# Row roots of a last normalisation moved from GpSimd to ScalarE and VectorE, in a fused two-layer GNN

## The edit

The row root leaves GpSimd. ScalarE writes the square root of the variance to `deviation` (`row_deviation`), and VectorE takes its reciprocal and one Newton step in four dependent operations on 128 x 2 elements, ahead of `add_rows`. The rows of ScalarE's and VectorE's programs in which they stand are in the diff.

```diff
+        deviation = sb("deviation", [P, 2])
+        row_rstd = sb("row_rstd", [P, 2])
+        correction = sb("correction", [P, 2])
@@ GpSimd
-            def row_root(p):
-                pool.wait_ge(l_veps, p + 1)
-                wait(pool, l_out, p)
-                n = pair_rows(p)
-                pool.tensor_tensor(rstd[:, 0:n], veps[:, 0:n], minus_half[:, 0:n], ALU.pow).then_inc(l_rstd, 1)
@@ GpSimd, in the loop over chunks
-                    for p in range(NPT - 1):
-                        if c == ROWS_DONE[p]:
-                            if p == 0:
-                                pool.wait_ge(s_hrow1, NT)
-                            row_root(p)
-                for p in range(NPT):
-                    if p == NPT - 1 or ROWS_DONE[p] >= NCHUNK:
-                        row_root(p)
@@ ScalarE
+            def row_deviation(p):
+                n = pair_rows(p)
+                act.wait_ge(l_veps, p + 1)
+                wait(act, l_rstd, p)
+                act.activation(deviation[:, 0:n], veps[:, 0:n], ACT.Sqrt).then_inc(l_deviation, 1)
@@ ScalarE, in the loop over node tiles v
                     own_scale(v + 1)
+                    if v == 3:
+                        row_deviation(0)
+                    if v % 2 == 0 and v > 2:
+                        row_deviation(v // 2 - 1)
                     if v == NT - 2:
                         for h in range(2):
                             adjacency_out(v + 1, h)
                     relu_turned(v)
                 relu_rows(NPT - 2)
                 relu_turned(NT - 1)
+                row_deviation(NPT - 2)
                 relu_rows(NPT - 1)
+                row_deviation(NPT - 1)
@@ VectorE
+            def row_root(p):
+                n = pair_rows(p)
+                dve.wait_ge(l_deviation, p + 1)
+                wait(dve, l_out, p)
+                dve.reciprocal(row_rstd[:, 0:n], deviation[:, 0:n]).then_inc(l_newton, 1)
+                dve.wait_ge(l_newton, 3 * p + 1)
+                dve.scalar_tensor_tensor(out=correction[:, 0:n], in0=row_rstd[:, 0:n], scalar=-0.5, in1=veps[:, 0:n], op0=ALU.mult, op1=ALU.mult).then_inc(l_newton, 1)
+                dve.wait_ge(l_newton, 3 * p + 2)
+                dve.tensor_tensor(correction[:, 0:n], correction[:, 0:n], row_rstd[:, 0:n], ALU.mult).then_inc(l_newton, 1)
+                dve.wait_ge(l_newton, 3 * p + 3)
+                dve.scalar_tensor_tensor(out=row_rstd[:, 0:n], in0=correction[:, 0:n], scalar=1.5, in1=row_rstd[:, 0:n], op0=ALU.add, op1=ALU.mult).then_inc(l_rstd, 1)
             def add_rows(p):
+                row_root(p)
                 dve.wait_ge(l_rstd, p + 1)
...
-                    last = dve.scalar_tensor_tensor(out=f_o[p % 2][:, u, :], in0=f_q[p % 2][:, u, :], scalar=rstd[:, u:u + 1],
+                    last = dve.scalar_tensor_tensor(out=f_o[p % 2][:, u, :], in0=f_q[p % 2][:, u, :], scalar=row_rstd[:, u:u + 1],
                                                     in1=x_tile(p * 2 + u), op0=ALU.mult, op1=ALU.add)
```

More of the change, by code:

```diff
@@ L294, in gnn_kernel @@
         l_rT = sem("l_rT"); l_prod = sem("l_prod"); l_r = sem("l_r"); l_stats = sem("l_stats")
-        l_aggr = sem("l_aggr"); l_veps = sem("l_veps"); l_rstd = sem("l_rstd")
+        l_aggr = sem("l_aggr"); l_veps = sem("l_veps"); l_rstd = sem("l_rstd"); l_deviation = sem("l_deviation"); l_newton = sem("l_newton")
         l_q = sem("l_q"); l_out = sem("l_out")
@@ L915, in _ @@
                     relu_rows(p)
+                    row_deviation(p)
             act.nop()
```

## The program it belongs to

```python
h = jnp.maximum(_layernorm(x, axis=-1), 0.0)
x = x + _L0_gnn_ref(h, src, dst, edge_type_2, ...)      # first layer: gathers, messages, gates, MLP
h = jnp.maximum(_layernorm(x, axis=-1), 0.0)
x = x + _L1_gnn_ref(h, src, dst, edge_weight, ...)

def _L1_gnn_ref(feat_in, edge_row, edge_col, edge_val, W1, b1, W2, b2, eps, offset, scale):
    msg = edge_val[:, None] * feat_in[edge_col]
    aggr = jax.ops.segment_sum(msg, edge_row, num_segments=feat_in.shape[0])
    aggr = aggr + (1.0 + eps) * feat_in
    h = jnp.maximum(aggr @ W1 + b1, 0.0) @ W2 + b2
    h = jnp.maximum(h, 0.0)
    mean = jnp.mean(h, axis=1, keepdims=True)
    var = jnp.var(h, axis=1, keepdims=True) + 1e-10
    return (h - mean) * scale * jax.lax.rsqrt(var) + offset
```

## Baseline

| what | value |
|---|---|
| time, median of 3 | 1114.51 us (1112.21 to 1116.04) |
| profiled execution | 1114.97 us, span 1113.1 us |
| busy, share of the span | PE 87%, PEld 80%, DVE 57%, ACT 21%, POOL 70% |
| chain that ended last, by engine | POOL 57%, issue 19%, PE 18%, DVE 3%, DMA 2%, ACT 1% |
| chain, by line | gathers L628 31%, gathers L645 23%, row roots L614 1% |
| mean granted TensorE clock | 0.903 of full speed |

### Profiler output for the unedited kernel

The page is one execution under the profiler, slowest core; times in us unless marked ns, Lnnn a source line. Parts: engine busy times, 40 slices in busy tenths (PEclk is TensorE's granted clock), DMA queues, the critical chain, the costliest instruction groups (busy, mean ns, idle before and its releaser), DMA issues.

```text
span 1113.1 us, 19456 instructions
## 1 busy us (share of the span) xinstructions
PE 965.8 (87%) x6859; PEld 887.5 (80%) x6859; DVE 629.2 (57%) x1873; ACT 235.9 (21%) x703; POOL 781.7 (70%) x932
## 2 busy tenths in 40 slices
PE   7999799898999998898999898789878788886886
PEld 6888577788988898897898787679777677776776
DVE  3576425765556565475675345557546655555643
ACT  4555300122212122122121121212111111110111
POOL 4534377677777777777777777746777777777774
PEclk9999855798989898899898898889899998899998
DMA  6411233333433333333333333423333333333332
GB/s 202 127 57 53 79 106 102 88 108 105 115 105 108 111 105 108 111 106 113 108 107 111 108 105 107 122 81 95 111 112 113 111 104 112 112 111 113 109 105 80
DMA packets 61670, 118.18 MB, mean 106 GB/s; under 512 B 13765, under 2 KB 37962, under 8 KB 61578
## 3 DMA queue, kind: packets, MB, share of 16 engines
q0 software_dynamic: 35232, 96.25, 30.1%
q1 hardware_dynamic: 26154, 20.44, 5.9%
q10 hardware_dynamic: 192, 0.27, 0.1%
HBM read 103.88 MB, written 13.03 MB: 105 GB/s over the span
## 4 chain that ended last, share of the span: by engine, by line
POOL 57%; issue 19%; PE 18%; DVE 3%; DMA 2%; ACT 1%; SPq 1%; ACTq 0%; DVEq 0%; POOLq 0%
POOL msgs L628 31%; POOL msgs L645 23%; PE bank L1643 3%; PE bank L1534 3%; PE bank L1526 3%; PE bank L1780 2%; PE bank L1801 2%; POOL rstd L607 1%; POOL rstd L614 1%; PE bank L1716 1%; PE bank L1791 1%; PE bank L1715 1%; PE bank L1663 0%; PE bank L1814 0%; DVE ysum L1127 0%
## 5 line engine op out<-in xcount | busy, mean ns | idle before, releaser
L628 POOL DMA_INDIRECT msgs<-msg_table,gidx x416 | 400.9, 964 | 142.3 <-issue 123.4
L645 POOL DMA_INDIRECT msgs<-g_table,got_i x318 | 307.5, 967 | 108.8 <-issue 92.8
L1643 PE MATMUL bank<-oh,msgs 128*128 128x80 f32 x1664 | 238.6, 305 | 31.0 <-DMA msgs<-msg_table,gidx 30.9
L1643 PEld LDWEIGHTS bank<-oh,msgs 128*128 128x128 f32 x1664 | 229.3, 221 | 40.2 <-DMA msgs<-msg_table,gidx 29.6
L1780 PE MATMUL bank<-oh,msgs 128*128 128x128 f32 x1272 | 172.6, 286 | 61.4 <-DMA msgs<-g_table,got_i 55.1
L1780 PEld LDWEIGHTS bank<-oh,msgs 128*128 128x128 f32 x1272 | 158.0, 198 | 74.7 <-issue 52.9
L1320 DVE TENSOR_SCALAR oh<-bank,got_s,got_w 128x128 f32<-128x128 f32 x318 | 109.1, 403 | 80.1 <-PE bank L1780 79.9
L1165 DVE TENSOR_TENSOR aggT<-aggT,bank 128x160 f32 x52 | 16.6, 319 | 156.1 <-PE bank L1643 156.1
L1314 DVE TENSOR_SCALAR shared<-bank,near_dst 128x128 f32<-128x128 f32 x175 | 60.2, 344 | 68.1 <-PE bank L1791 67.7
L1801 PE MATMUL bank<-e_mem,shared 128*128 128x128 f32 x700 | 92.3, 295 | 3.9 <-DMA shared<-g_table 3.9
L1801 PEld LDWEIGHTS bank<-e_mem,shared 128*128 128x128 f32 x700 | 90.5, 212 | 4.2 <-issue 4.1
(11 more groups left out here) (278 smaller groups left out, 1207.3 us busy)
## 6 DMA issues: line engine op xcount, KB each, us to landing
msgs<-msg_table,gidx POOLq DMA_INDIRECT x416, 2.7
msg_table<-yrow SPq DMA_DIRECT2D x50, 128.0 KB, 1.7
msgs<-g_table,got_i POOLq DMA_INDIRECT x318, 2.7
g_table<-aggT SPq DMA_DIRECT2D x25, 128.0 KB, 2.3
out_dram<-ih_raw SPq DMA_DIRECT2D x12, 256.0 KB, 2.7
xr<-in_x_dram SPq DMA_DIRECT2D x1, 1792.0 KB
xr<-in_x_dram SPq DMA_DIRECT2D x1, 896.0 KB, 5.3
shared<-g_table SPq DMA_DIRECT2D x7, 128.0 KB, 2.2
```

The costliest lines, as they stand in the source:

```text
L628: pool.indirect_dma_start(msgs[:, b, j, :], None, msg_table, bass.IndirectOffsetOnAxis(ap=gidx[:, t:t + 1], axis=0)).then_inc(s_gathered[b ...
L645: pool.indirect_dma_start(slot_msg[:, 3 * (c % 6) + n, :], None, table, bass.IndirectOffsetOnAxis(ap=got_i[:, t:t + 1], axis=0)).then_inc( ...
L1643: last = pe.matmul(bank[b][:, k * P:k * P + width], msgs[:, b, j, k * P:(k + 1) * P], oh[:, b, j, 0:width], start=(j == 0), stop=(j == GRO ...
```

## A guess before measuring

The prediction took GpSimd's back-to-back gathers feeding TensorE to bound the last stage, from about 773 to 1088 us. It summed 1114.5 - 6.3 + 0.8 = 1109.0 us, range 1105.5 to 1112.0.

## Timing with the edit

Faster: a run takes 1.1% less time than it did.

The changed kernel takes 1101.16 us (median of 5 runs, 1097.43 to 1103.04), the kernel before 1113.75 us beside it (median of 5, 1109.6 to 1116.04). The ratio is 0.9891, with a 95% interval of 0.987 to 0.9911: 12.6 us, or 1.1%, faster. The forecast was 5.5 us faster, 1109.0 us with a range down to 1105.5.

What follows compares the result with a forecast made beforehand.

Steps and rivals of the forecast that it cites:

- ten roots taken from GpSimd's stream: Last stage, 760 to 1100 us: each row root costs the gather stream 0.63 us, so removing ten gains 6.3 us.
- the first root: The eleventh root, at 759 us, lies where TensorE ends the chain of waits; nothing was counted for it.
- VectorE's and ScalarE's new work is free in the loop: Four VectorE operations of about 0.19 us and one 0.3 us ScalarE root per pair fit within VectorE's longer waits for TensorE.
- The loss at the end: Last root about 1.1 us against 0.74; previous pair's output about 0.4 us late behind ScalarE's relu; loss about 0.8 us.

## Looking back

### Why the prediction had the right direction and less than half of the gain

It was forecast that the kernel would become 5.5 us faster, by ten roots taken from GpSimd's stream (6.3 us) less 0.8 us at the end. It became 12.6 us faster. The gain came from GpSimd's stream: ten roots gave 6.3 us, the first root with its wait 3.8 us, and gathers that VectorE no longer held most of the rest.

**Main cause, foreseen.** GpSimd's indirect gathers set the pace of the last stage: each takes 0.95 us and the next starts 0.30 us later. A root between two gathers cost 0.63 us, its 0.73 us and 0.20 us around it in place of the pause. With eleven bare powers of constants put back on GpSimd in the changed kernel, the ratio to the kernel before rose from 0.9891 to 0.9961: 7.8 us of the gain were gone, 6.9 us for eleven powers at 0.63 us and most of the rest because gathers became long again. Ten roots at 0.63 us are the 6.3 us of the sum, and this term was right. TensorE's clock does not explain the gain: it was 0.918 in the changed kernel's profiled execution against 0.903, but the kernel before took 1110.3 to 1112.3 us in four executions at 0.904 to 0.907 and 1112.1 to 1114.7 us in eight at 0.914.

**The step that failed: the first root was counted as nothing.** The prediction left out the root at 759 us, because the chain of waits had TensorE as the engine that ended last up to 772.9 us. The first root stands where GpSimd waits 3.09 us for VectorE's variance, and its removal moved the next gather forward by 3.80 us. That came through to the end: the kernel before with only this root moved two chunks later took 1108.6 us against 1112.25 us (ratio 0.9962, 0.9948 to 0.9977), and in the changed kernel with powers on GpSimd, giving them back their waits cost 3.1 us (1112.02 against 1108.93 us). What misled was this link of the chain in the kernel before (start us, us, what):

```profile
770.51 2.25 PE bank L1780 x20
772.75 0.10 issue
772.86 0.96 POOL msgs L645
```

It names TensorE as the releaser of the 66th gather. The same gather on GpSimd's timeline:

```profile
771.60 0.96 POOL L645 DMA_INDIRECT msgs<-g_table,got_i  x1 [0.30 <-issue]
772.86 0.96 POOL L645 DMA_INDIRECT msgs<-g_table,got_i  x1 [0.30 <-PE bank L1780]
```

The idle time before it is 0.30 us, exactly the pause that every gather has with nothing to wait for (771.60 + 0.96 + 0.30 = 772.86). The release by TensorE was merely the last event ahead of it. In the changed kernel the 66th gather started at 767.07 us, 5.8 us earlier, with the same pause of 0.30 us ahead of it.

**A term that the sum did not have: gathers held by VectorE.** A gather that starts while VectorE runs one of the two output additions of a pair, which read two SBUF tensors, is held until that addition is nearly over, sometimes until both are. In the kernel before this struck ten of eleven pairs, 2.9 us in all; in the changed kernel one, 0.12 us. With the small differences of the other gathers, the gathers' lengths gave 2.7 us. That the additions met a better time was luck, not design: the change took away the root and put four small VectorE operations ahead of the additions, and in ten of eleven pairs the additions then began 0.07 to 0.28 us after the start of a gather and were over before the next. With two spare operations ahead of the additions the kernel before was 2.0 us faster (ratio 0.9982, 0.9968 to 0.9996) and had no long gather at the additions; with bare powers back on GpSimd the changed kernel had eight long gathers at the additions again. I had first blamed the output store that follows the additions; with the stores held back, nine of eleven by 17 to 19 us, nothing changed (ratio 0.9998, 0.9982 to 1.0013). The Trainium skill, on the page "SBUF — State Buffer", section "Who interferes with whom", says that a VectorE instruction with two SBUF inputs contends with a GpSimd instruction that reads SBUF, and that the one issued second blocks until the first is done; by that rule, the trace agrees for most of an addition: a gather begun 0.13 us after the first addition took 0.22 us longer; but one begun 0.76 us after it, with 0.11 us of the second addition still to run, took 0.95 us and was not held. That the gather's read of its indices is the read in question is my reading, and no run tried it.

**Right: VectorE's and ScalarE's new work is free in the loop.** The four operations take 0.16 to 0.17 us each, 0.77 to 0.85 us from the first start to the additions, near the estimate of 0.8, and the square root 0.20 us (0.3 was estimated). With all of it in place and GpSimd's stream as before (powers at the roots' places that wait for the variances), the kernel took 1112.02 us against 1112.25 us (ratio 0.9995, 0.9982 to 1.0009), and from the last gather ahead of the first root to the last gather of all it was 1.4 us shorter than before, by just what its gathers were shorter. ScalarE loads the table for the square root once, in 1.283 us. The Trainium skill gives about 1283 ns for one such load (page "ScalarE: Activation LUTs", section "What ACT_TABLE_LOAD costs"), and the trace agrees.

**The loss at the end was perhaps over-sized.** 0.8 us were expected, 0.6 us came out in one pair of traces. Half was for the last root and half for the pair before it. The profile after, at the end (timeline):

```profile
1091.39 0.20 ACT L835 ACTIVATE deviation<-veps 128x2 f32<-128x2 f32 x1
...
1091.62 0.17 DVE L1359 RECIPROCAL row_rstd<-deviation 128x2 f32<-128x2 f32 x1 [2.56 <-ACT deviation L835]
...
1092.41 0.88 DVE L1374 SCALAR_TENSOR_TENSOR ih_raw<-relT,row_rstd,xr 128x256 f32<-128x256 f32 x2
1092.93 0.38 ACT L828 ACTIVATE rel_raw<-bank 128x256 f32<-128x256 f32 x1 [1.34 <-PE bank L1828]
1093.35 0.43 DVE L1334 BATCH_NORM_STATS2 bst<-rel_raw 128x6 f32<-128x256 f32 x1
...
1094.03 0.15 DVE L1343 TENSOR_SCALAR veps<-mv 128x1 f32<-128x1 f32 x1
...
1095.28 0.48 DVE L1374 SCALAR_TENSOR_TENSOR ih_raw<-relT,row_rstd,xr 128x256 f32<-128x256 f32 x1
```

The pair before the last row does wait for ScalarE, 2.56 us, but its additions end at 1093.29 us, just as ScalarE ends the last row's relu at 1093.31, so nothing was delayed. The last root takes 1.25 us from the start of the variance to the start of the addition, against 1.01 us before (1108.71 to 1109.72): 0.24 us. From the last gather's start to the end of the span it is 15.2 us against 14.6; I did not settle where the other 0.4 us lie, and three executions of kernels with the old end took 14.0 to 15.2 us for this stretch, so the whole 0.6 us is within what executions differ. From the hand-over of the last addition's first store to the end of the span it is 3.6 us against 2.9, by one trace of each.

**The sum as measured.** 6.3 us for ten roots, 3.8 for the first, 2.7 for the gathers' lengths (net), less 0.6 at the end: 12.2 us, beside 12.6 us in the medians. The remaining 1.5 us between the two profiled spans arise ahead of the first gather that the change reaches, where the programs are the same.

### What to carry to other kernels

An in-order engine that sets the pace pays for every small foreign instruction and above all for its waits: look for the one wait among many free ones, here 3.09 us of the 3.8 us that a single root cost. Before an engine is taken as the pace-setter because a chain or a releaser names it, compare the idle time with that engine's usual pause; if they are equal, nothing was waited for. And where GpSimd's gathers are the limit, keep VectorE's large instructions with two SBUF inputs from running when a gather starts; a shift by a few tenths of a microsecond, even by added work, can pay.

### What the runs showed of the hardware that I had not expected

An indirect gather of 128 rows took 0.95 us on GpSimd, but up to 1.63 us when it started while VectorE ran an addition (or a centring) of 128 x 256 with two SBUF inputs; the extra time is about what was left of that operation less 0.12 us, or of both where two followed each other. A gather that started in the last 0.12 us, or 0.00 to 0.01 us behind the operation's start, was not held. Gathers that began while VectorE ran a statistics operation of the same 128 x 256 with one SBUF input took 0.94 to 0.96 us (63 cases). The other direction seems to be there too, by one case: in the changed kernel with waiting powers on GpSimd, a gather 0.08 us behind the start of the additions took 0.96 us, and the pair of additions took 0.92 us in place of 0.87 to 0.88. A gather right behind a power on GpSimd took 0.99 to 1.02 us. A store handed to its queue during a gather did not lengthen it (nine cases, 0.94 to 0.96 us).
